# Layer 3 of a four-layer graph network: three steps under the provisional shift, and another split of the masks

## The edit

For layer 3 the provisional shift now covers steps 0, 1 and 2 instead of 0 to 3, so that step 3 is under the shift of part 1 and the fade stands after AV 2. Planes 3 and 4 are opened before the shift of part 1 and closed right after it; plane 5 is opened and closed whole. The first 1024-wide maximum of half 1 stands before exponents 3 and 4 instead of between them; the spread of s1 of half 1 (SA) and AV 3 move behind plane 5; the value projection (V) stands behind AV 2 and the fade. GpSimd masks steps 10, 11 and 13 (before 10, 12, 13 and 14), TensorE 12, 14 and 15 (before 11 and 15). Layer 2 is as before.

```diff
--- before.py
+++ after.py
@@ -56,9 +56,9 @@
 DVE_LOW0 = (0, 2, 3, 5, 6)
 DVE_LOW1 = (3, 7, 10, 13, 17, 21, 25, 28, 30)
 EXTRA_S1 = (3, 5, 7, 9, 11, 13)
-PE_OPEN = (0, 1, 4, 5, 8, 9)
-POOL_MASKED = {2: (9, 10, 14), 3: (10, 12, 13, 14)}
-FIRST = HT
+PE_OPEN = {2: (0, 1, 4, 5, 8, 9), 3: (0, 1, 3, 4, 8, 9)}
+POOL_MASKED = {2: (9, 10, 14), 3: (10, 11, 13)}
+FIRST = {2: HT, 3: HT - 1}
 S_FLOOR = -6.0e4
 S1_ROW0, S1_ROW1 = DK, 3 * DH
 
@@ -86,9 +86,9 @@
     return layer == 3 and hf == 1
 
 
-def part_of(s):
-
-    return 0 if s < FIRST else 1 + s // T
+def part_of(layer, s):
+
+    return 0 if s < FIRST[layer] else 1 + s // T
 
 
 def make_schedule():
@@ -216,20 +216,17 @@
             put(("ELU", 1), ("LN", 3, 1), ("RT", 3, 1), ("NR", 3, 1), ("T", 3, 1))
             for s in range(3):
                 step(3, s)
-            put(("SC", 3, 1), ("MC", 3, 3), ("SV", 3, 1))
-            put(("SB", 3, 1), ("AV", 3, 0), ("AV", 3, 1), ("V", 3, 1), ("SA", 3, 1), *g[0][1])
+            put(("SC", 3, 1), ("SV", 3, 1))
+            put(("SB", 3, 1), ("AV", 3, 0), ("AV", 3, 1), ("AV", 3, 2), ("FD", 3), ("V", 3, 1), ("MB", 3, 3), ("MB", 3, 4), *g[0][1])
         left = g[1][0][:1] + g[1][1] if layer == 2 else g[1][1]
-        put(("MB", layer, 4), ("MB", layer, 5), ("C", layer, 1))
-        if layer == 3:
+        if layer == 2:
+            put(("MB", 2, 4), ("MB", 2, 5), ("C", 2, 1), *left[:1], ("CB", 2, 1), ("FD", 2))
+            step(2, 4)
+        else:
+            put(("C", 3, 1), ("CC", 3, 3), ("CC", 3, 4), *left[:1])
             step(3, 3)
-        put(*left[:1], ("CB", layer, 1))
-        if layer == 2:
-            put(("FD", 2))
-        else:
-            put(("AV", 3, 2), ("AV", 3, 3))
-        step(layer, 4)
-        if layer == 3:
-            put(("FD", 3))
+            step(3, 4)
+            put(("MC", 3, 5), ("SA", 3, 1), ("AV", 3, 3))
         put(("MC", layer, 6), *(left[1:3] if layer == 2 else left[1:2]))
         step(layer, 5)
         put(("AV", layer, 4), ("MC", layer, 7), *(left[3:] if layer == 2 else left[2:3]))
@@ -243,9 +240,9 @@
         step(layer, 7)
         put(("AV", layer, 6))
         if layer == 3:
-            put(("Z", 3, 10), ("PM", 3, 10), ("Z", 3, 8), ("EXP", 3, 8), ("AV", 3, 7), ("Z", 3, 9), ("EXP", 3, 9), ("MC", 3, 11))
-            put(("OUT", 3, 0), ("AV", 3, 8), ("Z", 3, 12), ("PM", 3, 12), ("EXP", 3, 10), ("AV", 3, 9), ("MC", 3, 15))
-            put(("Z", 3, 11), ("EXP", 3, 11), ("Z", 3, 13), ("PM", 3, 13), ("Z", 3, 14), ("PM", 3, 14), ("AV", 3, 10), ("Z", 3, 15))
+            put(("Z", 3, 10), ("PM", 3, 10), ("Z", 3, 8), ("EXP", 3, 8), ("AV", 3, 7), ("Z", 3, 9), ("EXP", 3, 9), ("MC", 3, 12))
+            put(("Z", 3, 11), ("PM", 3, 11), ("OUT", 3, 0), ("AV", 3, 8), ("EXP", 3, 10), ("AV", 3, 9), ("MC", 3, 14), ("Z", 3, 13))
+            put(("PM", 3, 13), ("Z", 3, 12), ("EXP", 3, 11), ("AV", 3, 10), ("MC", 3, 15), ("Z", 3, 14), ("Z", 3, 15))
             for s in range(12, 2 * T):
                 put(("EXP", 3, s), ("AV", 3, s - 1))
         if layer == 2:
@@ -852,7 +849,7 @@
 
             def close_plane(kind, layer, s):
 
-                bk, part = work_bank(kind, layer, s), part_of(s)
+                bk, part = work_bank(kind, layer, s), part_of(layer, s)
                 pe.wait_ge(c_ready, nth("C", layer, part))
                 for n in range(HT):
                     last = pe.matmul(bk[:, tile_cols(n)], c_col[:, part, n:n + 1].to_broadcast([P, P]), ident_h[:],
@@ -877,7 +874,7 @@
                     pe.wait_ge(exp_done, nth("EXP", 1, HT * 2 * HEADS - 1))
                 if s == 0 and layer == 3:
                     pe.wait_ge(hp_s, 2)
-                if s == FIRST:
+                if s == FIRST[layer]:
                     pe.wait_ge(first_faded, layer - 1)
                 if s == T and layer == 2:
                     pe.wait_ge(g_done, nth("G", 2, 1, HT - 1, 1))
@@ -965,6 +962,8 @@
                 elif kind == "CA":
                     close_plane("MB", at[0], 0)
                     close_plane("MB", at[0], 1)
+                elif kind == "CC":
+                    close_plane("MB", *at)
                 elif kind == "CB":
                     for s in (4 * at[1], 4 * at[1] + 1):
                         if s not in POOL_MASKED[at[0]]:
@@ -1118,7 +1117,7 @@
                 act.wait_ge(sink_s, layer - 1)
                 act.activation(fade_gat[:], sink[:], ACT.Exp).then_inc(fade_gat_s, 1)
                 act.wait_ge(fade_gat_s, layer - 1)
-                act.wait_ge(av_done, nth("AV", layer, FIRST - 1))
+                act.wait_ge(av_done, nth("AV", layer, FIRST[layer] - 1))
                 for n in range(HT):
                     bk, col = acc_place(0, n)
                     sums = bank[:, bk, col:col + VW]
@@ -1495,7 +1494,7 @@
             def plane_of(layer, s):
                 if s in POOL_MASKED[layer]:
                     return full("CP", layer)
-                return full("MB" if s in PE_OPEN else "MC", layer, s)
+                return full("MB" if s in PE_OPEN[layer] else "MC", layer, s)
 
             def exponents(layer, s):
```

## The program it belongs to

```python
def _L3_gnn_ref(h, adj, W, a):
    Wh = jnp.einsum('bnf,fo->bno', h, W)
    s1, s2 = Wh @ a[:Fout, 0], Wh @ a[Fout:, 0]
    e = s1[:, :, None] + s2[:, None, :]
    e = jnp.where(e > 0, e, 0.2 * e)
    e = jnp.where(adj[None, :, :] > 0, e, NEG_BIG)
    return jnp.einsum('bij,bjf->bif', jax.nn.softmax(e, axis=2), Wh)
...
h = jnp.maximum(_layernorm(x, axis=-1), 0.0)
x = x + _L3_gnn_ref(h, adj, L3_gnn_W, L3_gnn_a)
```

## Where the time went without the edit

| | |
|---|---|
| median of 3 runs | 223.27 us (222.73 to 223.65) |
| profiled execution | 223.75 us, span of its slowest core 221.9 us |
| busy share of the span: PE, DVE, ACT, POOL | 86%, 78%, 54%, 36% |
| matmul probabilities x values (L898), all of layers 2 and 3 | 256 matmuls, 34.2 us busy |
| exponents (L1509) on DVE | 32, 22.6 us busy, mean 741 ns |
| mask added by GpSimd (L1619) | 7, mean 1160 ns |
| granted TensorE clock of the slowest core | 0.985 |

### One profiled run, no edit

The page is one execution under the profiler, slowest core; times in us unless marked ns, Lnnn a source line. Parts: engine busy times, 40 slices in busy tenths (PEclk is TensorE's granted clock), DMA queues, the critical chain, the costliest instruction groups (busy, mean ns, idle before and its releaser), DMA issues.

```text
span 221.9 us, 5093 instructions; the slowest of 8 cores (219.9 to 221.9 us)
## 1 busy us (share of the span) xinstructions
PE 190.5 (86%) x1794; PEld 136.9 (62%) x1821; DVE 172.2 (78%) x496; ACT 120.6 (54%) x238; POOL 80.0 (36%) x76
## 2 busy tenths in 40 slices
PE   6878699797979788999898979899987989797994
PEld 6633465564725354565555647578766979486893
DVE  2588799386596775999988698496889996989962
ACT  2374574516216656775668356952864652656551
POOL 8210101112103653588468566674040410000260
PEclk9996999999999999999999999999996999999999
DMA  4899200000600200200000000000000000000011
GB/s 115 226 331 300 50 0 3 0 3 0 141 5 0 72 3 12 62 0 4 0 3 1 3 0 4 0 3 0 3 1 0 3 0 3 1 0 0 3 49 47
DMA packets 8056, 8.07 MB, mean 36 GB/s; under 512 B 1632, under 2 KB 7008, under 8 KB 8032
## 3 DMA queue, kind: packets, MB, share of 16 engines
q1 hardware_dynamic: 8032, 7.75, 12.3%
HBM read 5.65 MB, written 0.52 MB: 28 GB/s over the span
## 4 chain that ended last, share of the span: by engine, by line
PE 43%; DVE 20%; issue 14%; DMA 6%; ACT 6%; POOL 6%; SPq 3%; DVEq 0%; ACTq 0%; POOLq 0%
PE bank L898 9%; DVE junk L1372 6%; DMA adj_sb<-in_adj 5%; POOL p_lo L1595 4%; PE bank L665 4%; PE bank L709 3%; DVE junk_g L1476 3%; PE bank L708 3%; PE bank L760 3%; DVE p_lo L1378 2%; PE bank L858 2%; ACT p L1073 2%; PE bank L642 2%; PE bank L676 2%; PE bank L817 2%
## 5 line engine op out<-in xcount | busy, mean ns | idle before, releaser
L1595 POOL TENSOR_TENSOR p_lo<-p 128x1024 f16<-128x1024 f32 (+1 forms) x29 | 52.0, 1800 | 56.3 <-ACT p L1073 56.2
L1073 ACT ACTIVATE p<-bank 128x1024 f32<-128x1024 f32 (+1 forms) x48 | 41.9, 879 | 23.6 <-PE bank L709 12.7
L898 PE MATMUL bank<-v,adj_sb 128*128 128x129 f32 x256 | 34.2, 286 | 2.4 <-ACT adj_sb L1114 1.3
L898 PEld LDWEIGHTS bank<-v,adj_sb 128*128 128x128 f32 x256 | 31.7, 197 | 3.3 <-issue 3.0
L1372 DVE CUSTOM_DVE_ANT_0 junk<-bank,mask_a,mx 128x512 bf16<-128x512 f32 x40 | 29.1, 748 | 5.8 <-PE bank L665 3.7
L1372 DVE CUSTOM_DVE_ANT_0 junk<-bank,mask_a 128x512 bf16<-128x512 f32 x40 | 27.1, 687 | 7.4 <-PE bank L665 6.7
L1114 ACT ACTIVATE adj_sb<-adj_sb,s_col 128x512 f32<-128x512 f32 x32 | 22.4, 717 | 12.9 <-DVE adj_sb L1509 10.4
L709 PE MATMUL bank<-st_q,st_k 97*128 97x512 f16 x64 | 24.3, 379 | 2.5 <-issue 1.0
L665 PE MATMUL bank<-st_k,st_q 96*128 96x512 f16 x64 | 23.2, 381 | 2.0 <-DMA st_q<-low_r 0.7
L1509 DVE SCALAR_TENSOR_TENSOR adj_sb<-adj_sb,s_fall,bank 128x512 f32<-128x512 f32 x32 | 22.6, 741 | 1.6 <-PE bank L833 0.7
L1619 POOL TENSOR_TENSOR adj_sb<-adj_sb,mask_t 128x512 f32<-128x512 f32 x7 | 8.0, 1160 | 43.5 <-DVE adj_sb L1509 43.5
(11 more groups left out here) (189 smaller groups left out, 386.2 us busy)
## 6 DMA issues: line engine op xcount, KB each, us to landing
adj_sb<-in_adj SPq DMA_DIRECT2D x8, 512.0 KB, 11.9
x_sb<-in_x SPq DMA_DIRECT2D x2, 256.0 KB, 4.1
st_k<-high_r SPq DMA_DIRECT2D x4, 128.0 KB, 3.4
st_q<-high_r SPq DMA_DIRECT2D x4, 128.0 KB, 3.5
w_v<-in_v SPq DMA_DIRECT2D x4, 64.0 KB, 6.3
st_k<-low_r SPq DMA_DIRECT2D x2, 128.0 KB, 3.5
st_q<-low_r SPq DMA_DIRECT2D x2, 128.0 KB, 3.1
out<-x_sb SPq DMA_DIRECT2D x1, 256.0 KB, 2.3
```

The lines of the kernel that those rows point to most:

```text
L898: last = pe.matmul(bank[:, bk, col:col + VW], p_gat[:, s % 4, tile_cols(n)], values[:, kt], start=first, stop=(kt == T - 1), skip_group_ch ...
L1073: act.activation(p32[:, at, 0:width], flat, ACT.Exp, scale=scale).then_inc(exp_done, 1)
L1595: pool.tensor_tensor(p_lo[:, at, cols], p32[:, at, cols], p_hi[:, at, cols], ALU.subtract)\
```

## Timing with the edit

The kernel needs nearly the same time, 0.5% more.

The changed kernel took 223.78 us (median of 19 runs) against 222.84 us for the kernel before (19 runs): ratio 1.005, 95% interval 1.0032 to 1.0068, so 0.9 us slower. The profiled execution took 223.91 us, with a span of 222.1 us on its slowest core, core 0.

The account below looks back on a forecast made before the run. VectorE was taken to set the pace until the layer-3 shift of the second half, TensorE after it. Terms +0.43 + 0.3 - 0.1 - 0.05, about +0.6 us on 223.27, gave 223.9 us; range 222.8 to 225.0.

Parts of the forecast that it names:

- one plane less on TensorE: Before 199.1 us, between score columns and spread of s2: one plane fewer gains only 0.05 us, the spread starting right behind its input.
- The late bank: Fade ahead of the copy of v on ScalarE frees plane 5's bank about 201.9 us; TensorE reaches 207.4, not 207.1: +0.3 us.
- the strongest way to slower: Plane 6 closed too late, VectorE waits before its third maximum, the shift slides another microsecond: 225.0 us; chance of slower 0.20.
- The extra plane: Behind the shift of half 1, the new mask split gives TensorE one plane more on the path: +0.43 us.
- 0.1 us back: At the end, GpSimd's three adds in a row no longer hold TensorE back: 0.1 us returned.
- The reordered maxima and exponents: Between the two shifts, VectorE keeps the same four maxima and four planes, only reordered, so its chain does not shorten.

## Looking back

### Why the prediction was right, and where it was not

The forecast was 223.9 us, 0.6 over the kernel before and so no change by half a per cent; measured were 223.78 against 222.84 us, 0.94 more. Time and direction came out; the sum behind them did not.

**The main cause.** The change takes the making of plane 3, 0.43 us of TensorE, out of the stretch between the score columns of half 1 (SC, products two columns wide) and the spread of s2 (SB). Without it TensorE's granted clock falls to half, 1.2 GHz, for 3 to 4 us between 193 and 198.5 us on part of the cores: 4 of 8 in the profiled execution, none before, and over all profiled executions 8 of 24 cores without this work and 0 of 32 with it. There the products of steps 0 to 2 take 4.2 to 4.5 us, where the cores whose clock stayed up read 2.9, and VectorE, which sets the pace, waits 1.0 to 1.35 us for planes 3 and 4; from the provisional shift of half 0 to the end such a core takes 1.3 to 1.5 us longer than before, and the metric is the slowest of eight. With 0.43 us of products that nobody reads put into that gap the changed kernel took 223.04 against 222.94 us; with plane 3 alone moved behind the spread, the old kernel took 224.51 us. The Trainium skill, in "TensorE: Matmul & The Clock Gate", Part 1 (The HAM clock gate), describes a monitor of TensorE's activity that grants one of these two rates and runs freely, not restarted with the kernel. By that, equal programs fall on some cores and in some executions only, and the trace agrees: slices in the stretch read 1.00 or 0.50 apart from those of a transition, and four of eight cores fell.

**The step that failed.** I weighed what left the stretch before the final shift of half 0 by the path alone: one plane less on TensorE, 0.05 us of gain, since the spread starts right behind its input anyway; the clock had no term in the sum. The path did gain 0.03 us. But the trace of before showed only clock 1.00 in both stretches I read, and I took that as given. It was a state that the removed work upheld: just before it TensorE waited 0.78 us for h_t and then ran 1.02 us of products two columns wide.

**The late bank, 0.3 us.** I expected plane 5 to wait for ScalarE's fade and copy of v until 201.9 us, and TensorE to reach the shift of half 1 0.3 us late. The wait came: 1.49 us on a core whose clock stayed up, ending 2.86 us behind the final shift of half 0, 0.1 us sooner than forecast. The work behind it took 5.44 us where I had 5.5. So TensorE closed the first planes of half 1 8.30 us behind the final shift of half 0, against 8.13 before: the term was 0.17 us. Of it 0.10 us came through VectorE, which waited 0.13 us for plane 6 and so had the shift of half 1 later, and 0.07 us through TensorE, which began on it 0.29 instead of 0.22 us after it was there. The first is the mechanism I had named as the strongest way to slower, at a tenth of the microsecond that I gave it.

**The extra plane, 0.43 us, with 0.1 us back.** The plane cost 0.43 us. About 0.35 us came back by the trace, as the last products ran at 117 instead of 124 ns each; the stretch grew by 0.17 us, with the 0.07 us of the late bank in it. I had undersized what GpSimd's three masks in a row cost before. With the masks alone put back, the stretch after the shift of half 1 was 0.11 us shorter; the sum had 0.33 us for the two terms together.

**The reordered maxima and exponents.** Right: the same operations stand between the two shifts, 8.01 against 7.91 us on cores whose clock stayed up. So without the clock the change costs 0.24 us (-0.03, +0.17 and +0.11, within rounding), where I had summed 0.6; the missing 0.7 us of the measured 0.94 is the clock's, and that the forecast was near is the luck of two errors.

What stays open: how small a fill would do, and whether the place of the fill matters, as filling ahead of the score columns rests on two executions (2 of 16 cores with a mean clock below 0.996). Why the clock fell on four cores and not on the other four, whose TensorE did the same work, no run here shows.

### What to carry to other kernels

Before moving TensorE work out of a stretch in which TensorE has idle gaps, ask whether it keeps the clock up: a clock of 1.00 in the profile of before is a result of the order of the work, not a constant. When a small reordering costs more than its rows explain, compare the granted clock per core and per slice, and the distances between fixed points on the pacing engine on every core. Here two groups of cores showed the clock (8.01 and 8.96 to 9.32 us between the same two shifts), and what all cores shared was the path (0.24 us). If the clock is the cause, a few products that nobody reads, where TensorE would be idle, are the cheapest test and may be the cure.

### What the runs showed of the hardware that was not expected

In the 4.5 us up to the spread of s2 TensorE is busy 3.42 us (3.41 on one core) on every core of the changed kernel, with idle gaps of 0.78 and 0.26 us and narrow products between them, and 3.70 to 3.72 us on every core of the kernel before. With the first the clock fell on four of eight cores, with the second on none. The eight falls of layer 3 in the profiled executions begin 1.0 to 2.3 us behind the start of the products two columns wide; plane 3 stood 0.89 us behind it, so on two of the cores the clock fell some 0.1 us after the place where plane 3 would have begun. Once fallen, the clock stayed at half for 3 to 4 us though TensorE was busy 4.00 of 4.00 us. And the fall reached the pacing engine in either order of the work: 1.48 us from the provisional shift of half 0 to the shift of half 1 in the old order, 1.16 to 1.31 us in the new, each against the cores of the same execution whose clock stayed up.
